# Two attention layers on eight cores: the accumulating transfers of the second pass take a quarter of every unit instead of every other one

**Profiler page.** The page is one execution under the profiler, slowest core; times in us unless marked ns, Lnnn a source line. Parts: engine busy times, 40 slices in busy tenths (PEclk is TensorE's granted clock), DMA queues, the critical chain, the costliest instruction groups (busy, mean ns, idle before and its releaser), DMA issues.

```text
span 1876.5 us, 26020 instructions; the slowest of 8 cores (1872.4 to 1876.5 us)
## 1 busy us (share of the span) xinstructions
PE 1742.3 (93%) x9314; PEld 874.4 (47%) x9314; DVE 1815.5 (97%) x1946; ACT 1730.5 (92%) x2410; POOL 377.0 (20%) x485
## 2 busy tenths in 40 slices
PE   9999999999999999999999988788888888888888
PEld 6666666654444444444444443333333333333333
DVE  7999999999999999999999989999999999999998
ACT  7888888889999999999999879999999999999997
POOL 3472220012222122222222220000010000000010
PEclk9999999999999999999999989999999999999999
DMA  5000000004444244442444420000000000000000
GB/s 113 1 1 2 1 1 1 1 9 67 68 71 71 50 70 68 67 74 50 72 70 68 77 57 1 1 1 1 1 1 1 1 0 1 1 0 1 1 0 14
DMA packets 43930, 54.20 MB, mean 29 GB/s; under 512 B 4040, under 2 KB 41688, under 8 KB 43736
## 3 DMA queue, kind: packets, MB, share of 16 engines
q0 software_dynamic: 29328, 40.71, 13.2%
q1 hardware_dynamic: 14472, 11.83, 2.9%
HBM read 2.90 MB, written 0.59 MB: 2 GB/s over the span
## 4 chain that ended last, share of the span: by engine, by line
PE 60%; ACT 26%; DVE 7%; issue 7%; POOL 0%; ACTq 0%; DVEq 0%; POOLq 0%
PE ps L496 18%; ACT ps L788 18%; PE ps L433 17%; PE ps L505 16%; DVE negm L879 5%; ACT p_third L788 4%; PE ps L589 2%; ACT p_late L788 2%; PE ps L478 2%; ACT p_early L788 1%; PE ps L611 1%; DVE absd L835 1%; PE ps L633 1%; PE ps L469 0%; PE ps L517 0%
## 5 line engine op out<-in xcount | busy, mean ns | idle before, releaser
L879 DVE TENSOR_REDUCE negm<-ps 128x1 f32<-128x1024 f32 x648 | 740.0, 1215 | 15.1 <-PE ps L589 14.5
L589 PE MATMUL ps<-qs,th 128*128 128x512 f32 x1296 | 480.2, 453 | 117.3 <-ACT ps L788 65.9
L788 ACT ACTIVATE ps<-ps,negm 128x1024 f32<-128x1024 f32 x432 | 470.2, 1088 | 4.6 <-DVE negm L879 4.0
L866 DVE TENSOR_TENSOR psum_p<-p,psum_p 128x1536 f32<-128x1536 f32 (+1 forms) x288 | 434.5, 1557 | 5.5 <-ACT p L729 5.5
L729 ACT ACTIVATE p<-ps 128x1024 f32<-128x1024 f32 x432 | 411.4, 1025 | 25.3 <-PE ps L496 25.3
L835 DVE CUSTOM_DVE_ANT_1 absd<-ps,absd 128x920 f32<-128x920 f32 (+1 forms) x360 | 380.2, 1114 | 16.0 <-PE ps L433 13.8
L433 PE MATMUL ps<-psd,th 128*128 128x460 f32 (+3 forms) x1440 | 375.0, 399 | 2.9 <-DVE part L835 1.8
L589 PEld LDWEIGHTS ps<-qs,th 128*128 128x128 f32 x1296 | 196.7, 191 | 382.6 <-ACT ps L788 228.4
L496 PE MATMUL ps<-th,ph 98*128 98x512 f32 x1296 | 359.6, 412 | 1.7 <-DVE part L835 1.4
L676 ACT ACTIVATE absd<-ps 128x920 f32<-128x920 f32 (+1 forms) x360 | 323.9, 940 | 26.8 <-PE ps L433 12.0
L496 PEld LDWEIGHTS ps<-th,ph 98*128 98x128 f32 x1296 | 226.3, 188 | 177.0 <-ACT p L729 89.4
(11 more groups left out here) (103 smaller groups left out, 917.2 us busy)
## 6 DMA issues: line engine op xcount, KB each, us to landing
q<-p POOLq DMA_DIRECT2D x138, 192.0 KB, 3.0
q<-p_more POOLq DMA_DIRECT2D x69, 192.0 KB, 3.0
x_sb<-x SPq DMA_DIRECT2D x9, 256.0 KB, 6.5
qs<-warm SPq DMA_DIRECT2D x14, 144.0 KB, 2.5
th<-warm SPq DMA_DIRECT2D x1, 1152.0 KB, 14.8
psd<-warm SPq DMA_DIRECT2D x1, 1152.0 KB, 19.9
qs<-warm SPq DMA_DIRECT2D x1, 1152.0 KB, 8.0
qs<-qk SPq DMA_DIRECT2D x6, 192.0 KB, 3.0
```

Of the source, the lines that this page charges most:

```text
L589: mm = nc.tensor.matmul(buffer(r)[:, c, :], th[:, t * 128:(t + 1) * 128], qs[:, at:at + BANK], start=True, stop=True)
L788: nc.scalar.activation(to, scores, ACT.Exp, bias=negm[:, s, n, j:j + 1], accum_out=ssum[:, s, n, j:j + 1]).then_inc(t_exp, 1)
L866: nc.vector.tensor_tensor(total, mine, total, ALU.add).then_inc(p_summed, 1)
L879: nc.vector.tensor_reduce(negm[:, s, n, j:j + 1], buffer(r).rearrange("p a n -> p (a n)"), AX.X, ALU.max, negate=True).then_inc(t_max, 1)
```

**Old kernel.**

| | before |
|---|---|
| time, median of 3 runs | 1888.6 us (1888.57 to 1889.56) |
| profiled execution, its own time | 1878.28 us |
| its span, slowest core | 1876.5 us |
| PE / DVE / ACT / POOL busy | 1742.3 / 1815.5 / 1730.5 / 377.0 us |
| granted TensorE clock of the cores | 0.992 to 0.996 |
| `q0 software_dynamic` over the span | 40.71 MB, 13.2% of 16 DMA engines |

**Computes.**

```python
# layer 0, n = 96*96 = 9216, 32 inner channels
g, theta, phi = Wg@x + bg, Wt@x + bt, Wp@x + bp
att = softmax(theta^T phi, axis=-1)
x = Wo @ (g att^T) + bo + x
# layer 1, 8 inner channels for q and k, 64 for v
q, k, v = Wq@x + bq, Wk@x + bk, Wv@x + bv
att = softmax(q^T k, axis=-2)
out = v att^T + x
```

**Change tried.** The condition `by_dma` now holds for both units of each tile between the first and the last two, so VectorE adds three quarters of each of them, and the number of transfers doubles. `q3` has four buffers in place of two, with a semaphore each; a unit uses buffer `g % 4`, so that each follows every other tile. `column_sums` adds two buffers of `q3` for each unit. The zeroing of `qs`, which shares the memory of `q3`, is cut accordingly.

```diff
-    FREED = 2 * QW + 2 * UW
+    FREED = 4 * QW + 2 * UW
...
-            q3 = sb("q3", [128, 2, QW], F32, pass_b)
+            q3 = sb("q3", [128, 4, QW], F32, pass_b)
...
-        q3_added = [sem(f"q3_added{u}") for u in range(2)]
+        q3_added = [sem(f"q3_added{u}") for u in range(4)]
...
         def by_dma(g):
-            t, h = divmod(g % (2 * T), 2)
-            return 0 < t < T - 2 and t % 2 == h
+            return 0 < g % (2 * T) // 2 < T - 2
 
         def dma_sums(g):
-            return sum(by_dma(k) for k in range(g % 2, g + 1, 2))
+            return sum(by_dma(k) for k in range(g % 4, g + 1, 4))
...
-            zero_rows(2 * QW, FREED).then_inc(q_zero, 16)
+            zero_rows(4 * QW, FREED).then_inc(q_zero, 16)
             sp.wait_ge(z_mm, THIRDS)
-            zero_rows(0, 2 * QW).then_inc(q_zero, 16)
+            zero_rows(0, 4 * QW).then_inc(q_zero, 16)
...
                 for u in range(2):
-                    pe.wait_ge(q3_added[u], 16 * dma_sums((third + 1) * 2 * T - 2 + u))
+                    for g in range((third + 1) * 2 * T - 4 + u, (third + 1) * 2 * T, 2):
+                        pe.wait_ge(q3_added[g % 4], 16 * dma_sums(g))
...
-                    mm = nc.tensor.matmul(ps[3 * D:4 * D, 6 + u, 0:QW], ones[:, :], q3[:, u, :],
-                                          start=False, stop=True, skip_group_check=True)
+                    for c in (u, u + 2):
+                        mm = nc.tensor.matmul(ps[3 * D:4 * D, 6 + u, 0:QW], ones[:, :], q3[:, c, :],
+                                              start=False, stop=(c > 1), skip_group_check=True)
...
                     if by_dma(g):
-                        act.wait_ge(q3_added[g % 2], 16 * dma_sums(g))
+                        act.wait_ge(q3_added[g % 4], 16 * dma_sums(g))
...
                     if n > 1:
-                        pool.wait_ge(q3_added[g % 2], 16 * (n - 1))
+                        pool.wait_ge(q3_added[g % 4], 16 * (n - 1))
...
-                        nc.gpsimd.dma_start(q3[:, g % 2, :], source, accum_op=ALU.add).then_inc(q3_added[g % 2], 16)
+                        nc.gpsimd.dma_start(q3[:, g % 4, :], source, accum_op=ALU.add).then_inc(q3_added[g % 4], 16)
```

More of the change, by code:

```diff
@@ L388, in _ @@
             sp.wait_ge(p_summed, g + 1)
-            for u in range(2):
-                sp.wait_ge(q3_added[u], 16 * dma_sums(g - 1 + u))
-            zero_rows(2 * QW, FREED).then_inc(q_zero, 16)
+            for k in (g - 1, g):
+                sp.wait_ge(q3_added[k % 4], 16 * dma_sums(k))
+            zero_rows(4 * QW, FREED).then_inc(q_zero, 16)
             sp.wait_ge(z_mm, THIRDS)
-            zero_rows(0, 2 * QW).then_inc(q_zero, 16)
+            zero_rows(0, 4 * QW).then_inc(q_zero, 16)
             for k in range(X_SETS):
@@ L1048, in _ @@
                             pool.wait_ge(z_mm, third)
-                        nc.gpsimd.dma_start(q3[:, g % 2, :], source).then_inc(q3_added[g % 2], 16)
+                        nc.gpsimd.dma_start(q3[:, g % 4, :], source).then_inc(q3_added[g % 4], 16)
             def weigh_v(i):
```

**Effect.** Run time stayed within half a per cent, up by 0.37%.

The kernel after takes 1894.54 us against 1889.67 us, medians of 22 runs each; the ratio is 1.0037, with a 95% interval of 1.0019 to 1.0054. It became slower by 4 to 10 us: about 7.0 us at the ratio itself, and 4.9 us between the medians.

The account below looks back on a forecast made before the run. The prediction took TensorE to bound the second pass at 3.01 us a tile, so VectorE's relief brings nothing; 1888.6 us plus 2 us of added matmuls gave 1890.6 us, predicted as 1890.5 us, within 1885 to 1900 us.

Parts of the forecast that it names:

- That TensorE and not VectorE sets a tile of the second pass: Second pass, 420 to 1080 us: TensorE's matmuls follow without a gap, 3.01 us a tile; VectorE's saved 0.3 us becomes idle.
- the reading that led there: Second pass trace: ScalarE's idle 0.16 us ends with a score matmul; VectorE begins at 839.50, its exponentials end at 839.42.
- That the transfers would fit: Second pass: transfers double to two a tile, queue from 35.2% to about 70%, landing 3.0 us, buffer needed 6 to 7 us later.
- The strongest way to a slower end: Second pass: landings beyond 6 to 7 us make ScalarE wait 0.1 us a tile, about 1911 us; slower overall had 0.25.
- The step that failed: In `column_sums`, each third: two more matmuls with ones at 0.33 us, 3 x 0.66 = 2 us added on the path.

**Why the prediction was right about the limit and its sum too small.**

The main cause: the change adds two matmuls with ones to the column sums of each of the three thirds of the second pass, on TensorE, which sets the pace there; they take 1.29 us a third, 3.87 us in all. With these matmuls left out and the doubled transfers kept, the kernel took 1878.6 us against 1878.93 us of the kernel before. With the matmuls alone added to the kernel before, two thirds of the pass, from ScalarE's first copy of the column sums to its last, grew from 442.9 to 445.4 us, as in the kernel after, and its four runs (1880.36 to 1883.31 us) lie where five runs of the kernel after lie (1880.15 to 1883.48 us).

The prediction said 1890.5 us and gave "the same" the best chance, 0.65, and "slower" 0.25. The time is 1894.54 us, inside its range of 1885 to 1900 us. The sum forecast 2 us more than before; 4.9 us more were measured between the medians, and the interval of the ratio excludes no change at all.

- That TensorE and not VectorE sets a tile of the second pass was right. VectorE was recorded busy for 100.00 of 100 us before, and yet its fall to 87.03 us (0.39 us a tile, where 0.3 us were forecast) let no more tiles through. Of the reading that led there, one half held everywhere: ScalarE waited for score matmuls. The other, that VectorE began a tile within 0.1 us of the exponentials that it needed, was read at the end of a third and holds only late in one: early in the second third VectorE was about 4 us behind, and ScalarE still waited for score matmuls only.
- How near VectorE was to being the limit stood in the trace of the kernel before, where the prediction didn't look. Late by the reciprocals of the sums, VectorE runs behind early in the second third, without idle time (core 6; start, us, engine, line, operation):

```profile
653.19 5.96 DVE L866 TENSOR_TENSOR psum_p<-p,psum_p 128x1152 f32<-128x1152 f32 x4
653.31 2.86 ACT L729 ACTIVATE p_more<-ps 128x1024 f32<-128x1024 f32 x3 [0.17 <-PE ps L496]
...
659.06 3.02 DVE L866 TENSOR_TENSOR psum_p<-p_more,psum_p 128x1152 f32<-128x1152 f32 x2
...
662.00 5.96 DVE L866 TENSOR_TENSOR psum_p<-p,psum_p 128x1536 f32<-128x1536 f32 x4
```

The exponentials of `p_more` that it takes up at 659.06 had begun at 653.31. Three tiles in 662.00 - 653.19 = 8.81 us are 2.94 us a tile, against TensorE's 3.02 us, and so VectorE catches up within the third. With one of six score matmuls left out, the kernel before ran at this pace throughout and gained little (1874.14 us against 1878.93 us); the changed kernel with the same matmul left out took 2.79 us a tile and 1834.83 us. VectorE and TensorE were tied to within 3%, and the relief of one is worth 39.3 us as soon as the other is relieved too.

- That the transfers would fit was right: their queue takes 70.9% where about 70% was forecast, and they land in 3.3 us in place of 3.0, against a buffer needed 6 to 7 us later by the prediction's estimate. The strongest way to a slower end, late landings that stall ScalarE, did not come about: in the second pass ScalarE waited for TensorE alone.
- The step that failed is the size of the one cost on the path, "two more matmuls with ones in each third, at 0.33 us", 2 us in all. The row showed 0.66 us for `x2`, and `x2` was taken as two matmuls. It is the two records of one: six such matmuls in the whole kernel before stood there as twelve records of the line. Two more matmuls are four more records, 4 x 0.33 = 1.3 us a third, and the sum is 3.9 us, not 2. Put right, the forecast would have been about 1892.5 us.

Of the 4.9 us between the medians, 3.9 are shown by the runs with the matmuls taken out and put in. The rest, 1.0 us (3.1 us by the ratio, whose interval of 3.6 to 10.2 us holds 3.9 us as well), isn't in the two thirds between the first and the last copy of the sums. No cause for it is shown.

A rule of the Trainium skill bears on VectorE's share: "VectorE: DVE Perf Modes", section "The TRN2 errata — SBUF-src ops pay a fixed extra latency per instruction", gives an fp32 addition of two tensors (N + 151) / 0.96 ns. For 1152 elements that is an estimate of 1357 ns, and the trace of the kernel before agrees with 1355 ns. It is the duration of one instruction and not its share of a full engine: two additions recorded as 1773 and 1373 ns, 3.15 us together, went through in 2.94 us where VectorE was the limit, with one score matmul left out.

**What to carry to other kernels.**

Two engines that both show 100% busy need not both be the limit. Look, over the whole stage and not at one place, which of them catches up and then starts as soon as its input comes, and which one ends the others' waits; taking work off the first gives only idle time, until the second is lightened too. When work is moved off an engine with slack, count what the move adds to the one without: here two matmuls a third were all of the cost that the runs could place. And before a row is divided by its count, set the count against the number of calls in the program, since one call can stand there as several records.

**What the hardware showed that was not expected.**

- Transfers that accumulate from SBUF to SBUF, 192 KB each, ran at 82.5% of the 16 DMA engines, landed in 3.5 us, and delayed no engine but GpSimd, which waited 14.4 us for them between 500 and 1000 us; at 35.2% they landed in 3.0 us. The Trainium skill, "DMA: Bandwidth & Descriptors", section "Anatomy of one DMA — SWDGE (gpsimd) path", gives 2.0 us plus bytes / 436e3 for a transfer of that path, an estimate of 2.45 us for 192 KB. The traces don't agree: even at the lower share a landing took 3.0 us.
- Recorded durations overlap on a full VectorE by about 0.1 us for each instruction (3.15 us of records of two additions in 2.94 us), so a sum of durations overstates what such an engine needs by 7%.
